# Self-attention scores as 64-column stationary tiles, two heads on the two column halves of the matrix array

**Trace summary.** One profiled execution on the slowest core, in us unless ns is written; L12 is line 12 of the kernel. 1 busy time (PEld: TensorE's weight loads), 2 busy tenths in 40 slices (PEclk: granted clock), 3 DMA queues, 4 the chain that ended last, 5 costly groups with the idle time before them and its releaser, 6 DMA issues.

```text
span 1381.6 us, 21100 instructions
## 1 busy us (share of the span) xinstructions
PE 1323.2 (96%) x7456; PEld 1107.0 (80%) x7456; DVE 890.7 (64%) x1404; ACT 590.9 (43%) x1042; POOL 646.7 (47%) x583
## 2 busy tenths in 40 slices
PE   7899999999999999999999999999999998999986
PEld 6788788888888888888888888888888887877774
DVE  5666765566556655666666656665666677787774
ACT  4444344444444444444444444444444443555553
POOL 5633543355335433543355335443535341567752
PEclk9899999999999999999999999999999999999996
DMA  6100110001000100000000100010000020011001
GB/s 210 50 1 1 35 47 0 1 30 46 0 0 30 46 0 0 30 24 22 0 30 0 46 0 13 18 46 0 0 31 1 1 57 16 24 47 47 30 32 39
DMA packets 13103, 36.29 MB, mean 26 GB/s; under 512 B 3024, under 2 KB 3664, under 8 KB 11136
## 3 DMA queue, kind: packets, MB, share of 16 engines
q1 hardware_dynamic: 13056, 35.67, 7.5%
HBM read 31.47 MB, written 4.19 MB: 26 GB/s over the span
## 4 chain that ended last, share of the span: by engine, by line
PE 71%; DVE 14%; issue 6%; POOL 5%; ACT 3%; DMA 0%; DVEq 0%; POOLq 0%; SPq 0%; ACTq 0%
PE ps L380 9%; PE ps L346 9%; PE ps L381 8%; PE ps L382 8%; PE ps L348 8%; PE ps L347 8%; PE ps L393 8%; DVE prob L891 4%; PE ps L370 2%; PE ps L371 2%; DVE row_sum L881 2%; DVE by_cos L853 2%; ACT swapped L625 2%; PE ps L557 1%; PE ps L357 1%
## 5 line engine op out<-in xcount | busy, mean ns | idle before, releaser
L625 ACT ACTIVATE swapped<-ps 64x512 f32<-64x512 f32 x320 | 190.0, 594 | 495.6 <-PE ps L348 493.7
L1160 POOL TENSOR_TENSOR swapped<-swapped,const 128x512 f32<-128x512 f32 x160 | 217.5, 1360 | 384.8 <-ACT swapped L625 382.5
L346 PE MATMUL ps<-x_high,w_high 128*128 128x512 f32 x768 | 308.1, 401 | 3.2 <-DVE by_cos L853 1.8
L347 PE MATMUL ps<-x_low,w_high 128*128 128x512 f32 x768 | 300.9, 392 | 0.0
L348 PE MATMUL ps<-x_high,w_low 128*128 128x512 f32 x768 | 300.8, 392 | 0.0
L380 PE MATMUL ps<-wo_high,o_high 128*128 128x512 f32 x512 | 206.6, 404 | 0.7 <-DVE o_low L806 0.7
L381 PE MATMUL ps<-wo_low,o_high 128*128 128x512 f32 x512 | 200.2, 391 | 0.0
L382 PE MATMUL ps<-wo_high,o_low 128*128 128x512 f32 x512 | 199.9, 390 | 0.0
L1168 POOL TENSOR_TENSOR q_rot<-by_cos,swapped 128x512 f32<-128x512 f32 x128 | 165.9, 1296 | 49.6 <-DVE by_cos L853 42.1
L853 DVE TENSOR_TENSOR by_cos<-ps,const 128x512 f32<-128x512 f32 x160 | 107.5, 686 | 106.2 <-ACT swapped L625 91.2
L346 PEld LDWEIGHTS ps<-x_high,w_high 128*128 128x128 f32 x768 | 145.2, 189 | 38.1 <-DVE by_cos L853 7.8
(11 more groups left out here) (115 smaller groups left out, 1924.6 us busy)
## 6 DMA issues: line engine op xcount, KB each, us to landing
stage<-in_wqkv SPq DMA_DIRECT2D x7, 1536.0 KB, 6.2
stage<-in_wo SPq DMA_DIRECT2D x8, 1024.0 KB, 4.8
resid<-in_x SPq DMA_DIRECT2D x4, 1024.0 KB, 13.5
ctx_t<-in_ctx SPq DMA_DIRECT2D x16, 256.0 KB, 2.6
out<-final SPq DMA_DIRECT2D x16, 256.0 KB, 2.0
stage<-in_wqkv SPq DMA_DIRECT2D x1, 1280.0 KB, 9.2
raw_w<-in_f_w SPq DMA_DIRECT2D x1, 1024.0 KB
stage<-in_wqkv SPq DMA_DIRECT2D x1, 256.0 KB, 3.5
```

Of the source, the lines that this page charges most:

```text
L346: mm(acc, w_high[:, k, cols], x_high[:, k, tok], start=(k == 0), stop=False)
L347: mm(acc, w_high[:, k, cols], x_low[:, k, tok], start=False, stop=False)
L625: return nc.scalar.activation(dst, src, ACT.Copy)
L1160: gp.tensor_tensor(part, part, sin.unsqueeze(1).to_broadcast([P, 8, T]), ALU.mult)\
```

**Old kernel.**

| what | value |
|---|---|
| time, median of 3 runs | 1383.52 us |
| span of the profiled execution | 1381.6 us |
| TensorE matmul, busy | 1323.2 us (96%) |
| TensorE weight load, busy (overlaps matmul) | 1107.0 us (80%) |
| VectorE, ScalarE, GpSimd, busy | 64%, 43%, 47% |
| chain of work that ended last | TensorE 71%, VectorE 14%, issue 6%, GpSimd 5% |
| score matmuls in that chain | 8% |

**Reference program.**

```python
q = _apply_rope(q, cos, sin)
k = _apply_rope(k, cos, sin)
qg = q.reshape(B, G, rep, T, D)          # B=32, G=8, rep=4, T=64, D=128
scores = jnp.einsum('bgrtd,bgsd->bgrts', qg, k) * D ** (-0.5)
scores = jnp.where(causal, scores, -jnp.inf)
probs = jax.nn.softmax(scores, axis=-1)
```

**Change tried.** Each score product had a 128-column stationary tile: two heads of q (2 x 64 queries) against the 64 keys of one sequence. Each is now two products, one for each head, with a 64-column stationary tile. The first writes PSUM partitions 0 to 63, the second 64 to 127, which are the two column halves of the array. Results land where they did. The source has 32 calls where it had 16; waits and semaphores stay.

```diff
                     for b in range(4 * h, 4 * h + 4):
                         for j in range(2):
                             col = (score_columns(b, j) % 8) * T
-                            last = mm(ps[:, BANK_SCORE + h, col:col + T],
-                                      q_rot[:, j, b, :, :].rearrange("p a t -> p (a t)"),
-                                      k_rot[:, b * T:(b + 1) * T], start=True, stop=True)
+                            for half in range(2):
+                                last = mm(ps[half * T:(half + 1) * T, BANK_SCORE + h, col:col + T],
+                                          q_rot[:, j, b, half, :], k_rot[:, b * T:(b + 1) * T],
+                                          start=True, stop=True)
                     last.then_inc(scored, 1)
```

**Estimate beforehand.** The prediction took TensorE to bound the kernel where the change acts: 1383.5 us, less 48 for shorter score stages, plus 6 for waits on w_low, gives about 1342 us, with a range of 1328 to 1370 us.

**Outcome.** The edit cost 1.1% of the run time.

The kernel takes 1397.95 us, the median of 4 runs (1395.53 to 1399.7); the kernel before, run beside it, takes 1382.87 us. The ratio is 1.0109, 95% interval 1.0097 to 1.0121: about 15 us slower. The spans of the two profiled executions differ by as much, 1396.1 against 1381.6 us.

A forecast was written before the change was run, and what follows sets the result against it.

The forecast's parts named there:

- The score stage would fall from 3.49 us to an estimated 2.0 us: Self-attention scores on TensorE: 64 pairs at 28 ns plus entering and leaving the tiling; 1.5 us less a stage, 48 us in 32.
- The 28 ns a pair of the cross-attention's scores: Cross-attention scores, alternating column halves in 64-row tiles: 32 pairs in 0.90 us, a pace assumed to hold with 128 rows.
- The rival, halves that don't overlap, 1445 us: Score stages: 85 ns a pair, 5.4 us a stage, 1.9 us longer; chance of slower by over 0.2% was 0.10.
- What a score stage loses in length comes off the time unless another engine then ends last: Self-attention: TensorE hardly idles and the next projection starts once scores are issued, so the 48 us would come off the time.
- VectorE's one short wait per iteration should stay: Self-attention: VectorE's softmax follows the scores and the projections behind them, so no new wait was expected; no cost was counted.
- The wait for `w_low`, about 0.8 us at seven group changes, 6 us: Group changes: scores end before GpSimd finishes w_low, so TensorE waits about 0.8 us ahead of the next projection, seven times.

**Why the prediction was wrong.**

The main cause of the measured outcome is the longer loop over the groups, not the scores. With 64-column tiles in every stage, TensorE no longer keeps the instructions of one pass until the next: at each of the five returns the branch takes about 3.5 us where it took 0.2, and the pass is fetched again in nine packets of 16 KB (76 instruction packets in all instead of 28). TensorE stands still for 28.0 us in all in ten waits that no semaphore explains, two at each return, and its clock falls behind them. The same change with TensorE's loop written out as straight code took 1360.81 us instead of 1397.95; the old scores in straight code took 1381.53, so the loop itself cost nothing while it was short; and the old scores in a loop padded with idle waits took 1414.5, with the same standstills. Some 37 us of what the change was to bring went this way. Length alone does not decide it: with the change in the second and third chunk of a group only, a pass had as many instructions as the padded one (1,657) and was kept, and the kernel took 1360.11 us. By an estimate that no run tested, it depends on where the pass lies: the ones that were kept reach into seven packets, and the ones fetched anew into eight.

- *The score stage would fall from 3.49 us to an estimated 2.0 us, 48 us in all.* Right: 2.01 us, 47.4 us in all. The 28 ns a pair of the cross-attention's scores carried over from 64 rows to 128: 31 ns were measured, with leaving the stage in them. The Trainium skill, "TensorEngine Tiling (Array Packing)", section "Key Properties", says that different tiles can load weights and multiply in parallel, and that a change of the tiling mode drains TensorE; the trace agrees with the first (31 ns a pair against 109). As to the second, it shows 0.36 us of idle time ahead of the loads of one score stage, but its first matmul starts 0.32 us behind the last one ahead of it, against 0.23 before: about 0.1 us a stage.
- *The rival, halves that don't overlap, 1445 us.* It did not happen: the kernel got slower with the stages faster than ever. The forecast had the right sign for the stage and looked for the other side in the wrong place.
- *"What a score stage loses in length comes off the time unless another engine then ends last."* This step failed. It left out that TensorE can also wait for its own instructions, a term the forecast put at nothing and that came to 28.0 us of standstill and some 37 us in all. The diff doubles the score products in a loop body that had 1,440 load and matmul instructions a pass, and brings it to 1,696; with waits, register instructions and the branch, 1,529 and 1,785 by the trace. The Trainium skill, "Runtime: NRT & Kernel Launch", section "Instruction fetch mechanics", gives TensorE room for 2048 instructions, refilled in blocks of 16 KiB, and says that a taken branch whose target is not in "the current 2-page window" stalls for a fetch. The packets of 16 KB and the branch of 3.5 us agree. A window of two such blocks does not: the kernel before returned over 1,529 instructions, about six packets, with a branch of 0.2 us and no fetch. Nor does a count against the room foretell it: 1,785 instructions are below 2048 and were fetched anew all the same. How much is kept was not measured here beyond the estimate above.
- *VectorE's one short wait per iteration should stay.* It failed for the first chunk of a group, at a cost of 15.0 us. There VectorE copies `wo_high`, the high part of the output weights, during the scores, and GpSimd then computes `wo_low`, the low part. Counted from the start of the scores, they end 1.48 us earlier, but `wo_low` starts as late as before (2.0 us against 2.1), and the two subtractions of the row maximum, which began 1.2 us ahead of the end of `wo_low` before, now begin 2.4 us ahead of it. The timelines (start us, length us, engine, line), first of the kernel before, then of the kernel after, show them 2.32 us and 4.63 us long:

```profile
613.47 4.58 POOL L1153 TENSOR_TENSOR wo_low<-stage,wo_high 128x2048 fp32r<-128x2048 f32 x1 [14.03 <-DVE wo_high L818]
...
616.87 2.32 DVE L873 TENSOR_TENSOR prob<-prob,row_max 128x512 f32<-128x512 f32 x2
619.30 0.69 DVE L853 TENSOR_TENSOR by_cos<-ps,const 128x512 f32<-128x512 f32 x1
```

```profile
622.25 4.62 POOL L1154 TENSOR_TENSOR wo_low<-stage,wo_high 128x2048 fp32r<-128x2048 f32 x1 [14.02 <-DVE wo_high L819]
...
624.47 4.63 DVE L874 TENSOR_TENSOR prob<-prob,row_max 128x512 f32<-128x512 f32 x2
629.02 0.68 DVE L854 TENSOR_TENSOR by_cos<-ps,const 128x512 f32<-128x512 f32 x1
629.76 0.50 PE L346 MATMUL ps<-x_high,w_high 128*128 128x512 f32 x1 [1.77 <-DVE by_cos L854]
```

  The multiplication that makes `by_cos`, which TensorE's third projection needs, comes behind them in VectorE's order, and TensorE waits 1.77 us for it. With the change in the second and third chunk only these waits were gone (1.8 us in all, as before). One such subtraction takes 0.68 us where GpSimd is idle. The first of the two took 1.72 us before, 1.18 us of them beside `wo_low`, and 2.95 us after, 2.40 us of them beside it: it is longer by about the time of the overlap, as if it stood still until GpSimd was done. The second took 0.68 us before and 1.76 after, beside GpSimd's next product. The additions of the mask, which read PSUM, kept their 0.68 us beside the same `wo_low`. That the subtractions wait for GpSimd is read from this overlap; no run here moved `wo_low` away to test it.
- *The wait for `w_low`, about 0.8 us at seven group changes, 6 us.* Right in kind and near in size: in straight code it shows seven times, 4.4 us in all. In the kernel with the loop it shows only twice, 1.3 us, because the standstill for instructions mostly covers it.

Without the fetches the forecast of 1342 us would have met 1360.81 us, inside its range of 1328 to 1370 us; the 18.8 us between them are mostly the waits for `by_cos` with the clock behind them.

**What to carry to other kernels.**

When a change multiplies the instructions of a loop body, count the body for that engine and look at the packets of the instruction queue, at the time of the branch itself and at issue waits behind it, before the gain of the faster instructions is counted: here a change worth 47 us in its stage ended 15 us slower. The cure can be as plain as the cause: write the loop out, or apply the change in fewer stages, so that the body is still kept, which here gave 1360 us in either way. And a stage that gets shorter moves the engines behind it against each other, so each stage of an unrolled body is to be looked at by itself.

**What the runs showed of the hardware that was not expected.**

The body of a loop can be long and still cost next to nothing at its branch (1,529 instructions a pass, 0.2 us a branch, no packet fetched at five returns), and 256 more of them cost two standstills of about 3 us each. Two bodies of 1,657 instructions came out on either side: one was kept, and the other was fetched anew at every return. Straight code fetches nearly as many packets (64 against 76) and shows neither of these waits. The second standstill comes only four matmuls behind the first and on an otherwise free engine, in the padded kernel as well, and a packet's fetch starts in each of the two or just ahead of it: one return costs more than one fetch.
